# Routing each token's row to the lists of its four chosen experts, in a gated attention and mixture-of-experts block

### What is the reference?

```python
x = x + tanh(g_xattn[0]) * xattn(ctx_2048, layernorm(x), b, seq_len)    # 16 heads of 8
x = x + tanh(g_ffn[0]) * ffn(layernorm(x), ...)

def ffn(x, ...):                     # x: 2048 tokens x 128
    xn = xf * rsqrt(mean(xf * xf) + EPS) * norm_scale
    logits = xn @ wg + bg            # 2048 x 16
    vals, idx = top_k(logits, 4)
    gates = softmax(vals)
    gate_full = ...                  # zero for the 12 experts not chosen
    h = einsum('th,ehd->etd', xn, w1) + b1[:, None, :]
    a = minimum(h[..., ::2], 7.0);  b = clip(h[..., 1::2], -7.0, 7.0)
    s = a * sigmoid(1.702 * a) * (b + 1.0)
    y = einsum('eti,eih->eth', s, w2) + b2[:, None, :]
    return x + einsum('eth,te->th', y, gate_full)
```

### What was edited?

After the attention of a batch, the four largest logits of each token give a slot number in a list in DRAM for each chosen expert (a running count by matmuls with triangular and all-ones matrices). GpSimd scatters the row of the token (fp16 high and low part, gates, destinations; 640 bytes) to the four slots. The lists are zeroed first. Tables of 80 entries give the expert and the list position of each tile of 128 rows. The expert stage loads 79 such tiles in 20 units of four, transposes them, uses the weights of the tile's expert by a register, adds biases by a matmul, scales by the gate and scatters the result rows to DRAM, four rows a token. These are read back, and summed with the residual. Weights are prepared during the attention; one of the four low-part subtractions of a batch moves from GpSimd to VectorE; the loops are unrolled.

```diff
+TILES = (B * S * TOP) // S + E - 1
+UNIT = 4
+UNITS = -(-TILES // UNIT)
+POOL_LO = 3
+ROUTE_GROUPS = ((0, 4), (4, 8), (8, 10), (10, 12), (12, 13), (13, 14), (14, 15), (15, 16))
 # sync: the lists are zeroed, tiles are loaded, results are read back
+            def zero_fill(n):
+                lo, hi = ZERO_GROUPS[n]
+                for j in range(lo, hi):
+                    sp.dma_start(slot_rows[0:E * SLOTS, :].rearrange("(e j p) c -> j p e c", e=E, p=S)[j],
+                                 zeros[:, :].unsqueeze(1).to_broadcast([S, E, ROW])).then_inc(zero_in[n], 16)
...
+            def load_unit(u):
+                if u >= XT_SLOTS:
+                    sp.wait_ge(xT_done, u - XT_SLOTS + 1)
+                    sp.wait_ge(pick_ready, u - XT_SLOTS + 1)
+                at_tile = tile_rows(u)
+                for t in range(tiles_of(u)):
+                    sp.dma_start(xt[u % XT_SLOTS][:, t, :].bitcast(I32), slot_rows...[bass.ds(at_tile[t], 1), :, :]...)
...
+            for n in range(G):
+                sp.dma_start(mix[n], mixed.rearrange("(s q) d -> s (q d)", s=S)[:, n * N * TOP:(n + 1) * N * TOP]).then_inc(mix_in[n], 16)
 # gpsimd
+            def scatter(b, k):
...
+                nc.gpsimd.indirect_dma_start(out=slot_rows, out_offset=bass.IndirectOffsetOnAxis(ap=slot_i[:, b, k:k + 1], axis=0),
+                                             in_=rows[:, b, :].bitcast(I32), ...).then_inc(rows_out, 16)
-                    nc.gpsimd.tensor_tensor(hidl[e % HID_SLOTS][:, :], hid[e % 2][:, :], hidh[e % HID_SLOTS][:, :],
-                                            ALU.subtract).then_inc(hidl_ready, 1)
+            def scatter_out(u):
+                pool.wait_ge(y_ready, u + 1)
+                pool.wait_ge(dest_ready, u + 1)
+                for t in range(tiles_of(u)):
+                    k = UNIT * u + t
+                    nc.gpsimd.indirect_dma_start(out=mixed, out_offset=bass.IndirectOffsetOnAxis(ap=dest_i[:, k:k + 1], axis=0),
+                                                 in_=ybuf[u % Y_SLOTS][:, t, :], ...).then_inc(y_out[u % Y_SLOTS], 16)
 # scalar
+            for u in range(UNITS):
+                unit_silu(u)
+                if u >= LAG + 1:
+                    unit_out(u - LAG - 1)      # four evictions of 128x128, scaled by the gates
+                unit_hidden_hi(u)
 # vector, in the attention steps
+            def weights_lo(b, par, i):         # for i == 3
...
+                if n is not None: choose(n) / places(n) / slot_keys(n) / slot_numbers(n) / gates(n)
+                for e in EXPERTS_LO_AT.get(b, ()):
+                    expert_lo(e)
 # vector, in the expert stage
-            run_groups(dve, group, finish)
+            for u in range(UNITS):
+                if u + 1 < UNITS:
+                    unit_tokens(u + 1)         # PSUM to SBUF, 128x1024 fp16
+                unit_linear(u)                 # clamp, 128x512
+                unit_hidden(u)                 # times silu, 128x512
+                unit_pick(u)                   # gate and destination of each row
+                unit_sum(u)
+                unit_hidden_lo(u)              # 128x512
 # tensor
+            def unit_up(u, experts):
...
+                for j, (dst, done) in enumerate(((p_ha, ha_done), (p_hb, hb_done))):
+                    for t in range(tiles_of(u)):
+                        d = dst[par][:, t * S:(t + 1) * S]
+                        hi, lo, bias = (weight(experts[t], 2 * part + j) for part in (0, 1, 3))
+                        nc.tensor.matmul(d, hi, xT[par][:, t, 0, :], start=True, stop=False)
+                        nc.tensor.matmul(d, hi, xT[par][:, t, 1, :], start=False, stop=False)
+                        nc.tensor.matmul(d, lo, xT[par][:, t, 0, :], start=False, stop=False)
+                        last = nc.tensor.matmul(d, bias, ones[:, :], start=False, stop=True)
+                    last.then_inc(done, 1)
```

More of the change, by code:

```diff
@@ L39 @@
 BIG = 3e38
[L40 to L44, removed]
+ROW = D + 2 * E
+SLOTS = B * S
+EXPERTS_AT = {b: (b - 3,) for b in range(3, 19)}
+EXPERTS_LO_AT = {b: (b - 3,) for b in range(3, 16)} | {16: (13,), 17: (14,), 18: (15,)}
+TILES = (B * S * TOP) // S + E - 1
+UNIT = 4
+UNITS = -(-TILES // UNIT)
+XT_SLOTS, HID_SLOTS, Y_SLOTS = 4, 3, 3
+LAG = 2
+WALL = 9
+POOL_LO = 3
+ROUTE_GROUPS = ((0, 4), (4, 8), (8, 10), (10, 12), (12, 13), (13, 14), (14, 15), (15, 16))
+ZERO_GROUPS = ((0, 1), (1, 4), (4, 8), (8, 16))
+X_GROUPS = ((0, 1), (1, 2), (2, 4), (4, 8), (8, 12), (12, 16))
+SKIP = 1048576.0
+FAR = 1048576.0
 def flamingo_block(nc, x, ctx_mem, seq_len, g_xattn, g_ffn, key_bias, norm_scale, wg, bg, w1, b1, w2, b2, out):
@@ L200, in at, with x_group, route_group_ending, tiles_of @@
             return bass.ds(t * w, w)
-        def value(eng, count):
-            return count if isinstance(count, int) else eng.to_reg(count)
         def early(b, n):
-            return isinstance(b, int) and b < n
-        PARTS = (slice(0, EARLY_BATCHES), slice(EARLY_BATCHES, B))
+            return b < n
         def at_step(b, n):
-            return isinstance(b, int) and b == n
+            return b == n
+        def x_group(b):
+            return next(n for n, (lo, hi) in enumerate(X_GROUPS) if lo <= b < hi)
+        def route_group_ending(b):
+            return next((n for n, (lo, hi) in enumerate(ROUTE_GROUPS) if hi - 1 == b), None)
+        def tiles_of(u):
+            return min(UNIT, TILES - UNIT * u)
+        def wide(u):
+            return slice(0, tiles_of(u) * S)
+        def rows16(b):
+            return rows[:, b, 0:D].bitcast(F16)
+        def xt16(slot, t, half):
+            return xt[slot][:, t, 0:D].bitcast(F16)[:, half * D:(half + 1) * D]
         def heads(t):
@@ L259, in _ @@
                 sp.dma_start(dst, src).then_inc(s, 16)
[L260 to L265, removed]
+            load(2)
+            sp.wait_ge(zeros_ready, 1)
+            zero_fill(0)
+            load(3)
             sp.dma_start(w1f[:, :].rearrange("p (e n) -> p e n", e=E), w1.rearrange("e h n -> h e n")).then_inc(w1_in, 16)
@@ L267, in _ @@
             sp.dma_start(w2f[:, :].rearrange("p (e n) -> p e n", e=E), w2.rearrange("e h n -> h e n")).then_inc(w2_in, 16)
-            with sp.Fori(0, G) as n:
+            zero_fill(1)
+            load(4)
+            load(5)
+            sp.wait_ge(bst_ready, 1)
+            sp.dma_start(bias_rows, bst[:, :, :]).then_inc(bias_out, 16)
+            zero_fill(2)
+            sp.wait_ge(bias_out, 16)
+            sp.wait_ge(wall_zero, 1)
+            sp.dma_start(wall[0:2, :, 6:9, :].rearrange("h e c i -> h e (c i)"),
+                         bias_rows.rearrange("e h c -> h e c")).then_inc(bias_in, 16)
@@ new lines, in _ @@
+            sp.wait_ge(tabs_ready, 1)
+            sp.wait_ge(rows_out, 16 * B * TOP)
+            for n in range(len(ZERO_GROUPS)):
+                sp.wait_ge(zero_in[n], 16 * (ZERO_GROUPS[n][1] - ZERO_GROUPS[n][0] + (n == 3)))
+            for u in range(UNITS):
+                load_unit(u)
+            for n in range(Y_SLOTS):
+                units = len(range(n, UNITS, Y_SLOTS))
+                last = UNITS - 1
+                short = (UNIT - tiles_of(last)) if last % Y_SLOTS == n else 0
+                sp.wait_ge(y_out[n], 16 * (UNIT * units - short))
@@ L330, in _, with scatter_batch, step @@
                 query_lo(b, b)
[L332 to L337, removed]
-            query_scale(2, 0)
-            def step(b, half, par, exists):
+            constants()
+            query_scale(2, 0)
+            def scatter_batch(b):
+                n = next(n for n, (lo, hi) in enumerate(ROUTE_GROUPS) if lo <= b < hi)
+                return ROUTE_GROUPS[n][1] + 3 + b - ROUTE_GROUPS[n][0]
+            def step(b, par, exists):
+                moved = [m for m in range(B) if scatter_batch(m) == b]
                 if exists(-2):
@@ L343, in step @@
                 for i in range(NB):
-                    if exists(0):
+                    if exists(0) and i < POOL_LO:
                         weights_lo(b, par, i)
+                    for m in moved:
+                        scatter(m, i)
                     if i == 0 and exists(2):
@@ L519, in tail, with unit_silu @@
-            def tail(n):
-                hidden_hi(n, E - 1)
-                collect(n)
-            act.wait_ge(b1_ready, 1)
-            run_groups(act, group, tail)
+                for e in EXPERTS_AT.get(b, ()):
+                    expert_hi(e)
+            run_batches(step)
+            def unit_silu(u):
+                par = u % 2
+                act.wait_ge(ha_done, u + 1)
+                if u >= 2:
+                    act.wait_ge(hid_ready, u - 1)
+                nc.scalar.activation(silu[par][:, wide(u)], p_ha[par][:, wide(u)], ACT.Silu, scale=ALPHA / W_SCALE).then_inc(silu_ready, 1)
@@ L527, in _ @@
+            for u in range(UNITS):
+                unit_silu(u)
+                if u >= LAG + 1:
+                    unit_out(u - LAG - 1)
```

(181 more changed lines are left out.)

611 lines of the change are left out of this document (320 added, 291 removed).

### What does the profiler show before the change?

The page is one execution under the profiler, slowest core; times in us unless marked ns, Lnnn a source line. Parts: engine busy times, 40 slices in busy tenths (PEclk is TensorE's granted clock), DMA queues, the critical chain, the costliest instruction groups (busy, mean ns, idle before and its releaser), DMA issues.

```text
span 312.9 us, 7137 instructions
## 1 busy us (share of the span) xinstructions
PE 263.8 (84%) x2202; PEld 162.2 (52%) x2202; DVE 273.9 (88%) x664; ACT 210.9 (67%) x426; POOL 207.7 (66%) x252
## 2 busy tenths in 40 slices
PE   0569889797978889966298999999999999999992
PEld 0457777585767667755143433444444444444441
DVE  5678888999898989888779999989999899989990
ACT  3477989887887878856478886655555555555651
POOL 2977889888787878879336776554545455544551
PEclk9999999999999999999999999999999999999997
DMA  3547800000000000000000000001000010001001
GB/s 82 146 132 212 246 3 1 3 2 0 0 0 0 0 0 0 2 2 2 0 2 0 1 0 2 2 0 36 1 0 0 0 34 0 0 0 34 0 2 34
DMA packets 10437, 7.66 MB, mean 24 GB/s; under 512 B 1664, under 2 KB 9904, under 8 KB 10416
## 3 DMA queue, kind: packets, MB, share of 16 engines
q1 hardware_dynamic: 9840, 7.39, 8.3%
q10 hardware_dynamic: 576, 0.01, 0.1%
HBM read 6.35 MB, written 1.05 MB: 24 GB/s over the span
## 4 chain that ended last, share of the span: by engine, by line
DVE 35%; issue 28%; POOL 21%; PE 11%; DMA 1%; DVEq 1%; ACT 1%; POOLq 1%; SPq 0%
POOL hidl L368 18%; DVE mx L575 8%; DVE bank L802 3%; DVE gated L806 3%; PE bank L856 2%; DVE xn L629 2%; DVE vst L554 2%; DVE x1s L602 2%; PE bank L846 2%; DVE att L594 2%; PE bank L867 2%; POOL sel L336 1%; DMA xall<-in_x_dram 1%; PE bank L835 1%; DVE rden L590 1%
## 5 line engine op out<-in xcount | busy, mean ns | idle before, releaser
L368 POOL TENSOR_TENSOR hidl<-hid,hidh 128x512 f16<-128x512 f32 x64 | 74.1, 1158 | 65.7 <-ACT hidh L496 65.7
L312 POOL TENSOR_TENSOR probl<-prob,probh 128x512 f16<-128x512 f32 x64 | 74.8, 1170 | 1.9 <-ACT prob L414 1.9
L510 ACT ACTIVATE silu<-bank,b1a 128x512 f32<-128x512 f32 x64 | 43.7, 683 | 39.6 <-PE bank L964 39.4
L414 ACT ACTIVATE probh<-bank 128x512 f16<-128x512 f32 x64 | 38.3, 599 | 23.1 <-PE bank L867 23.1
L802 DVE TENSOR_SCALAR bank<-bank,b1b 128x512 f32<-128x512 f32 x64 | 48.3, 754 | 5.7 <-PE bank L964 3.6
L962 PE MATMUL bank<-xh,w1h 128*128 (+1 forms) x128 | 49.4, 386 | 2.2 <-DVE hid L811 1.9
L963 PE MATMUL bank<-xh,w1l 128*128 (+1 forms) x128 | 49.2, 384 | 0.0
L964 PE MATMUL bank<-xl,w1h 128*128 (+1 forms) x128 | 49.1, 383 | 0.0
L496 ACT ACTIVATE hidh<-hid 128x512 f16<-128x512 f32 x64 | 40.2, 629 | 12.7 <-DVE hid L811 11.6
L846 PE MATMUL bank<-kqT 27*128 27x128 f16 x256 | 35.4, 306 | 14.4 <-DVE mx L575 13.3
L811 DVE SCALAR_TENSOR_TENSOR hid<-bank,gated 128x512 f32<-128x512 f32 x64 | 44.3, 692 | 2.5
(11 more groups left out here) (124 smaller groups left out, 552.0 us busy)
## 6 DMA issues: line engine op xcount, KB each, us to landing
call<-in_ctx_dram SPq DMA_DIRECT2D x16, 128.0 KB, 2.1
w1f<-in_L_ffn_w_dram SPq DMA_DIRECT2D x1, 2048.0 KB, 8.7
xall<-in_x_dram SPq DMA_DIRECT2D x16, 64.0 KB, 1.9
out_dram<-outb SPq DMA_DIRECT2D x4, 256.0 KB, 2.3
b2r<-in_L_ffn_b_dram SPq DMA_DIRECT2D x2, 8.0 KB, 3.0
len_i<-in_itok_Bx_dram ACTq DMA_DIRECT2D x1, 8.0 KB, 3.1
kb<-in_L_xattn_b_dram ACTq DMA_DIRECT2D x1, 0.5 KB, 3.1
gx<-in_g_xattn_dram ACTq DMA_DIRECT2D x1, 0.5 KB, 3.9
```

The source lines that it names most:

```text
L312: nc.gpsimd.tensor_tensor(probl[par][:, i, :, :], prob[par][:, i, :, :], probh[par][:, i, :, :], ALU.subtract).then_inc(lo_ready, 1)
L368: nc.gpsimd.tensor_tensor(hidl[e % HID_SLOTS][:, :], hid[e % 2][:, :], hidh[e % HID_SLOTS][:, :], ALU.subtract).then_inc(hidl_ready, 1)
L414: last = nc.scalar.activation(p[par][:, i, :, :].rearrange("p j s -> p (j s)"), p_exp[i % 2][:, :], ACT.Exp)
```

### What were the times without the change?

| what | value |
|---|---|
| time, median of 3 runs | 314.41 us (314.33 to 314.49) |
| the profiled execution: time, span | 314.72 us, 312.9 us |
| busy: PE, DVE, ACT, POOL | 263.8, 273.9, 210.9, 207.7 us |
| first clamp of the expert stage starts | 162.48 us |
| last down product ends, last store is issued | 307.6 us, 310.25 us |
| granted TensorE clock, mean | 0.993 |

### What was predicted before the run?

VectorE was taken to bound attention and expert units: experts start at 162.5 + 24 + 6 = 192.5 us and end at 282.5; the tail gives 307.4, and 1.8 more about 309, set at 310 us, range 288 to 338.

### Did it help?

Run time went up by 23.2%.

The changed kernel takes 387.66 us (386.55 to 388.15, 4 runs) against 314.43 us: a ratio of 1.2325, 95% interval 1.2294 to 1.2355, 73.2 us slower. The forecast's sum treated neither GpSimd nor TensorE as a limit. GpSimd's scatters held up the attention stage and the end of the run, and TensorE set the pace of the expert stage.

What follows compares the result with a forecast made beforehand.

Steps and rivals of the forecast that it cites:

- the forecast's term for it: Attention stage: VectorE's added low parts and routing, less 0.8 us idle time, cost 1.5 us a batch, 24 us in all.
- the opposite case: Strongest way to slower: a scatter holds GpSimd 1.3 us, not under 1.07; units 18 us, attention some 10 longer; about 335 us.
- 6 us there for last slots, scatters, table and load: Between attention and experts: last slots, scatters, table and first load add 6 us, so experts start at 192.5 us.
- VectorE's 3.85 us a unit plus waits, 4.3: Expert stage: clamp, hidden product, low part, token copy, picks and add; 86 us for 20 units and 4 to fill.
- 3.0 us for TensorE: Expert stage: 56 products and transposes of 128 columns per unit of four tiles, at the dense stage's rate.
- 22.4 us: Tail after the last scatter lands (2.5 us): reading 4 MB back 17.4, three sums 2.1, store 2.9 with its issue.

### Why the prediction of 310 us was wrong

**The outcome.** 387.66 us measured, forecast 310 with a range of 288 to 338 and faster a little likelier than slower. The largest cause is the scatters on GpSimd: with both kinds replaced by plain DMAs of the same sizes the kernel took 348.8 us, 38.9 of the 73.2 us lost. The register addresses of the weights are the second: taking them away as well gave 326.9 us, 21.9 less. Neither had a term in the forecast sum. The third is the attention stage without scatters, which grew by more than the forecast's term for it.

**The row scatters, sized as free.** The sum set them to nothing, since no row priced them, and put 1.3 us into the opposite case, which was to cost 10 us in the attention and 18 in the units. A scatter holds GpSimd 1.28 us, so the condition of the opposite case was the true one; but its size fell short. With its own terms it adds up to 338 us (310, 18 and 10), not to 335, and even that is 50 us under the time measured; its 18 us in the units did not come from the scatters at all (see the units below). Replacing the 64 row scatters alone gave 358.6 us, 29.1 less. Some 10 us lie in the batches, where VectorE was also 14.9 us busier at the same 762 instructions; about 18 lie behind the last batch. The forecast had 6 us there for last slots, scatters, table and load. In fact 36 scatters, 46 us by their pace, were still to come at the last eviction of queries and keys at 170.2 us, because the rows of a batch are scattered four to seven steps after its own step, eight scatters in some steps. The first scatter starts at 86.8 us. The last batches' normalisations, which have a step on GpSimd, stood behind scatters in its queue: the last slot number was ready at 222.0 us, against 198.6 with plain DMAs, and the first tile's load was issued at 232.7 us, against 204.6. An earlier place for the scatters, while GpSimd still had room (busy for 53.8 of 80 us from 20 to 100 us), was not tried, so how much of the 29.1 us is the price of a scatter and how much its place in the program stays open.

The Trainium skill, "SBUF — State Buffer", section "SBUF: two separate sides", says that VectorE and GpSimd share a pair of ports under an exclusive lock, which some of VectorE's instructions need and which is held for a whole instruction. The trace agrees: while GpSimd filled the weights with zeros in one run, an instruction of VectorE of 0.17 us took 4.66 us. The token norm on VectorE took 866 ns on average with the scatters and 512 without. It is GpSimd's subtractions that held it, not the scatters as such: beside a scatter alone it took 0.40 us, and over 2 us where a scatter had pushed two subtractions onto it.

**The units, sized by the wrong engine.** The forecast took VectorE's 3.85 us a unit plus waits, 4.3, with 3.0 us for TensorE at the column rate of the dense stage. VectorE's seven instructions add up to 3.5 us; but a unit took 5.48 us, since TensorE was the limit. Its 48 products a unit came 0.062 or 0.124 us apart, 0.37 us for four, with weights addressed by a register, and 0.24 us for four with constant addresses. The forecast's 0.053 us for 128 columns, a quarter of a 512-column stream, is close to the constant case, in which TensorE is busy for 3.1 us a unit, and says nothing of the registers. The term that failed is TensorE's 3.0 us a unit: it leaves out 711 register instructions in TensorE's queue, nine a tile, each with 0.096 us to the weight load behind it. Constant experts took 21.9 us off without scatters, and 21.7 us with the row scatters in place.

The 21.9 us are what the next limit left, not the whole price of the registers. With constants a unit takes 4.05 us, and ScalarE's queue is full: Silu, four evictions, 1.8 us for the issue of the four plain DMAs that stand in for the scatters, and the high part. No run had VectorE as the limit of a unit, so the 4.3 us of the forecast was not tested.

The Trainium skill, "TensorE: Matmul & The Clock Gate", section "Back-to-back issue gap", gives some 81 ns for a sustained product of 128 columns with its weight load. The runs measured 0.06 us a product with constant addresses and 0.093 us with registers; the measurement decides.

**The result scatters, a drain that was not foreseen.** Four take 5.1 us, under TensorE's 5.48, so they did not set the unit. But the results of the last four units come faster than that: ScalarE starts their evictions at 343.3, 345.8, 347.4 and 351.8 us, while their scatters start at 345.6, 350.7, 355.8 and 361.0 us. The last goes out at 363.5 us, 15 us after TensorE's last product. The forecast let the stage end with the units. Replaced by plain DMAs of ScalarE alone the kernel took 377.5 us, 10.1 less, and the units stayed at the same pace.

**VectorE's added work, under-sized.** The forecast had 1.5 us a batch, 24 us. Without any scatter the last eviction of queries and keys starts at 160.0 us against 129.6, 30 us later, and from it to the first clamp of the experts pass 54 us where before 33 us passed. So the experts start 52 us late without scatters, where the forecast had 24 and 6. The direction was right. Taking the fourth low part of the probabilities and the low weights off VectorE gave 338.9 us, 9.8 less than the 348.8 without scatters, and by an estimate from the trace some 4 us of that saving were lost again to GpSimd's zero fill of the weights, beside which an instruction of VectorE of 0.17 us took 4.66 us. The nominal 1.9 us a batch came back as 0.8. The rest lies in routing, in its chain through several engines for the last batches and in lengthened instructions; how it divides was not tried.

**What held.** The read-back, sums and store were to take 22.4 us: they took 20.7, from 365.65 to 386.4 us of the span. That is luck in part. The forecast had 17.4 us of reading and 2.1 of sums. The first quarter had landed after 5.0 us, and then VectorE's twelve sums filled 12.3 us almost without a gap. The dense expert stage of 145 us did shrink, to 104 us. The zero fill of 21 MB was in no term; the batches take 9.4 us both while its traffic fills the DMA engines (41.9 to 70.2 us) and after it, at 103.5 to 113.0 us, in the kernel without scatters, so it shows no price there.

**Balance.** With neither scatters nor registers (326.9 us) the kernel is still slower than the 314.4 us of before. Its first clamp of the experts comes 53 us later than before (215.9 us), from there to TensorE's last down product pass 82 us in place of 145, and 27 us follow in place of 5. So the 64 us that 79 tiles save over the dense stage are more than spent by the longer attention and routing (53) and by the tail (21). Scatters 38.9, registers 21.9 and VectorE's two low parts 9.8 make 70.6 of the 73.2 us, but the last was measured beside the registers and not on top of them, so this sum is only taken as additive.

### What carries over to other kernels?

Price an indirect DMA as an instruction of GpSimd before anything is moved onto it: here 128 rows cost 1.28 us whatever their size (512 or 640 bytes), and 143 of them are 183 us of an engine that was already busy for two thirds. Count what is left for it to do when the stage ahead of the consumer ends, not only its average load. When data-dependent weights replace fixed ones, price a product by the register form, 0.093 us here and not 0.06. When a plain DMA stands in for something in an experiment, add its issue to the queue of the engine that issues it before calling another engine the limit.

### What did the runs show of the hardware that was not expected?

- A scatter of 128 rows takes 0.97 us of GpSimd and 0.30 us to the next, for rows of 640 and of 512 bytes alike.
- Four plain DMAs issued by ScalarE took 1.8 us of its queue, so a plain DMA is not free for a computing engine either.
- With weights by register, products come 0.062 or 0.124 us apart; with constants every gap is 0.05 to 0.07 us. The longer gaps go with the register instructions in TensorE's queue: a weight load starts 0.096 us after one. Once the queue had got ahead, 20 products with register addresses ran 0.056 us apart.
- The same VectorE instruction was more than twice as long beside a busier GpSimd: the mean of the second shift row went from 229 to 520 ns with one more subtraction a batch on GpSimd.
- Beside a scatter alone the token norm on VectorE took 0.40 us against 0.33, beside two subtractions in a row over 2 us, and beside GpSimd's zero fill of 5.3 us an instruction of 0.17 us took 4.66 us.
